# One transformer layer on one core: the diagonal mask moves from TensorE to VectorE, the reciprocal of the row sums from VectorE to GpSimd

## What was changed

In all pairs but the first (`pair.i` > 0) PE no longer issues the fifth matmul of a step; `scores_ready` is signalled by the fourth. DVE adds a 128x128 fp32 block `neg_block` (-3e38 on its diagonal) to the diagonal block of the scores, in place in PSUM, signals a new semaphore `masked`, and `maxima` waits for that. In all pairs DVE's reciprocal is gone; POOL computes it as row sum to the power -1, as soon as `exp_done` has come, and then waits for its own `recip_done` before it multiplies. Three constants more are made by POOL at the start.

```diff
-        N_CONST = 14
+        N_CONST = 17
...
+            const(pool.memset(neg_block[:, :], 0.0))
...
+            const(pool.memset(powers[:, 3 * NT:3 * NT + 1], -1.0))
...
                         split_qk(pair, k, t)
+                        wait_apart(pool, exp_done, pair.step0 + k * SPH + t + 1)
+                        pool.tensor_tensor(inv_sum[:, t % 4:t % 4 + 1], row_sum[:, t % 4:t % 4 + 1],
+                                           powers[:, 3 * NT:3 * NT + 1], ALU.pow).then_inc(recip_done, 1)
                         wait_apart(pool, recip_done, pair.step0 + k * SPH + t + 1)
...
+                by_pe = pair.i == 0
...
-                    pe.matmul(bank, q, k_lo[:, k, half], start=False, stop=c != own)
-
-                bank = ps[:, SCORES + 2 * (t % 2) + own, :]
-                pe.matmul(bank[:, (t % 4) * P:(t % 4 + 1) * P], neg_diag[:, :], ident_b[:, :],
-                          start=False, stop=True).then_inc(scores_ready, 1)
+                    ins = pe.matmul(bank, q, k_lo[:, k, half], start=False, stop=c != own or not by_pe)
+
+                if by_pe:
+                    bank = ps[:, SCORES + 2 * (t % 2) + own, :]
+                    ins = pe.matmul(bank[:, (t % 4) * P:(t % 4 + 1) * P], neg_diag[:, :], ident_b[:, :],
+                                    start=False, stop=True)
+                ins.then_inc(scores_ready, 1)
...
-            def reciprocals(pair, k, t):
+            def mask(pair, k, t):
+
                 n = pair.step0 + k * SPH + t
-                dve.wait_ge(exp_done, n)
-                dve.reciprocal(inv_sum[:, (t - 1) % 4:(t - 1) % 4 + 1],
-                               row_sum[:, (t - 1) % 4:(t - 1) % 4 + 1]).then_inc(recip_done, 1)
+                dve.wait_ge(scores_ready, n + 1)
+                own = ps[:, SCORES + 2 * (t % 2) + t // 4, t % 4 * P:(t % 4 + 1) * P]
+                dve.tensor_tensor(own, own, neg_block[:, :], ALU.add).then_inc(masked, 1)
...
-                dve.wait_ge(scores_ready, n + 1)
+                if pair.i == 0:
+                    dve.wait_ge(scores_ready, n + 1)
+                else:
+                    dve.wait_ge(masked, n + 1 - 2 * SPH)
...
+                        if pair.i > 0:
+                            mask(pair, k, t)
                         maxima(pair, k, t)
-                        if not (pair.i == 0 and k == 0 and t == 0):
-                            reciprocals(pair, k, t)
```

More of the change, by code:

```diff
@@ L74, in layer_kernel @@
         neg_diag = sb("neg_diag", [P, P], BF16)
+        neg_block = sb("neg_block", [P, P])
         ones = sb("ones", [P, P])
@@ L78, in layer_kernel @@
         tie = sb("tie", [P, GROUP])
-        powers = sb("powers", [P, 3 * NT])
+        powers = sb("powers", [P, 3 * NT + 1])
         emb_sb = sb("emb_sb", [P, D])
@@ L198, in layer_kernel @@
         scores_ready = sem("scores_ready")
+        masked = sem("masked")
         max_done = sem("max_done")
@@ L354, in _ @@
             const(pool.memset(powers[:, 2 * NT:3 * NT], 0.5))
+            const(pool.memset(powers[:, 3 * NT:3 * NT + 1], -1.0))
             pool.wait_ge(const_ready, count[0])
-            for m, fill in ((ident, 1.0), (ident_b, 1.0), (neg_diag, NEG)):
+            for m, fill in ((ident, 1.0), (ident_b, 1.0), (neg_diag, NEG), (neg_block, NEG)):
                 const(pool.affine_select(out=m[:, :], in_=m[:, :], compare_op=ALU.not_equal, fill=fill,
@@ L1330, in _ @@
             drain = Pair(8)
-            reciprocals(drain, 0, 0)
             for t in range(T_LAG):
```

## The program it belongs to

```python
dots = jnp.einsum('bhid,bhjd->bhij', q, k) * jnp.exp(temperature)
eye = jnp.eye(n, dtype=bool)
dots = jnp.where(eye, NEG_MAX, dots)
attn = jax.nn.softmax(dots, axis=-1)
out = jnp.einsum('bhij,bhjd->bhid', attn, v)
```

## Where the time went without the edit

| | |
|---|---|
| median of 3 runs | 509.86 us (508.5 to 510.01) |
| the profiled execution, its time | 509.83 us |
| its span | 508.1 us |
| granted TensorE clock, mean | 0.992 of 2.4 GHz |
| PE busy | 485.5 us, 96% of the span |
| DVE busy | 405.3 us, 80% |
| ACT busy | 369.7 us, 73% |
| POOL busy | 238.3 us, 47% |

### Profiler output for the unedited kernel

How to read it: one execution, slowest core, us unless ns; L and a number is a source line. 1 busy time by engine, 2 the same in 40 slices (tenths; PEclk the granted TensorE clock), 3 DMA queues, 4 the chain that set the end, 5 groups by cost and what they waited for, 6 DMA issues and landing times.

```text
span 508.1 us, 10652 instructions
## 1 busy us (share of the span) xinstructions
PE 485.5 (96%) x3584; PEld 396.5 (78%) x3584; DVE 405.3 (80%) x752; ACT 369.7 (73%) x696; POOL 238.3 (47%) x234
## 2 busy tenths in 40 slices
PE   2999999999999999999999999999999999998887
PEld 2955788888888888888888888888888888894564
DVE  5369999878887886788877887788778899988752
ACT  1258788887788778877888788878887887743555
POOL 1102585766356635653266536654664436443000
PEclk9999999999999999999999999999999999997999
DMA  6500029333933493361640783087308730000002
GB/s 238 200 1 0 2 53 213 79 84 78 196 67 83 83 196 65 94 124 43 141 110 10 167 167 84 11 180 153 83 10 182 151 84 0 1 2 1 1 18 68
DMA packets 29608, 44.73 MB, mean 88 GB/s; under 512 B 3328, under 2 KB 21248, under 8 KB 29312
## 3 DMA queue, kind: packets, MB, share of 16 engines
q1 hardware_dynamic: 28992, 44.21, 37.4%
q10 hardware_dynamic: 576, 0.00, 0.1%
HBM read 6.46 MB, written 1.05 MB: 15 GB/s over the span
## 4 chain that ended last, share of the span: by engine, by line
PE 89%; DVE 6%; ACT 2%; DMA 2%; issue 1%; SPq 0%; POOL 0%; DVEq 0%; ACTq 0%
PE ps L688 23%; PE ps L672 21%; PE ps L656 11%; PE ps L657 11%; PE ps L598 5%; PE ps L731 3%; PE ps L593 2%; PE ps L866 2%; PE ps L660 2%; DMA arena<-in_wqkv_rows 2%; PE ps L877 1%; PE ps L568 1%; PE ps L802 1%; DVE pt_lo L1292 1%; DVE neg_max L1304 1%; DVE v_all L1369 1%
## 5 line engine op out<-in xcount | busy, mean ns | idle before, releaser
L425 POOL TENSOR_SCALAR probs<-probs,inv_sum 128x1024 f32<-128x1024 f32 x128 | 144.7, 1131 | 183.3 <-DVE inv_sum L1298 180.6
L1304 DVE TENSOR_REDUCE neg_max<-ps 128x1 f32<-128x1024 f32 x128 | 156.7, 1224 | 63.8 <-PE ps L660 63.7
L980 ACT ACTIVATE pt_hi<-ps 128x512 fp32r<-128x512 f32 x256 | 139.1, 595 | 39.6 <-PE ps L672 39.6
L1292 DVE TENSOR_TENSOR pt_lo<-ps,pt_hi 128x512 fp32r<-128x512 f32 x256 | 162.5, 677 | 1.5 <-ACT pt_hi L980 1.5
L688 PE MATMUL ps<-pt_hi,v_slot 128*128 128x256 f32 x512 | 149.9, 326 | 0.0
L1000 ACT ACTIVATE probs<-ps,neg_max 128x1024 f32<-128x1024 f32 x128 | 142.5, 1113 | 1.5 <-DVE neg_max L1304 0.7
L672 PE MATMUL ps<-ident,probs 128*128 128x128 f32 x1024 | 133.8, 274 | 0.7 <-DVE v_all L1201 0.6
L688 PE MATMUL ps<-pt_lo,v_slot 128*128 128x256 f32 x512 | 127.4, 280 | 0.0
L672 PEld LDWEIGHTS ps<-ident,probs 128*128 128x128 f32 x1024 | 109.9, 140 | 1.3 <-DVE v_all L1201 0.7
L688 PEld LDWEIGHTS ps<-pt_hi,v_slot 128*128 128x128 f32 x512 | 96.5, 188 | 9.7 <-issue 9.7
L688 PEld LDWEIGHTS ps<-pt_lo,v_slot 128*128 128x128 f32 x512 | 97.0, 190 | 8.8 <-issue 8.8
(11 more groups left out here) (149 smaller groups left out, 434.5 us busy)
## 6 DMA issues: line engine op xcount, KB each, us to landing
q_st<-arena SPq DMA_DIRECT2D x28, 256.0 KB, 3.7
k_hi<-arena SPq DMA_DIRECT2D x28, 256.0 KB, 5.1
k_lo<-arena SPq DMA_DIRECT2D x28, 256.0 KB, 5.3
v_slot<-v_all SPq DMA_DIRECT2D x14, 512.0 KB, 3.9
arena<-arena SPq DMA_DIRECT2D x28, 256.0 KB, 5.7
f_sb<-in_f SPq DMA_DIRECT2D x2, 1024.0 KB, 10.6
x<-in_tok SPq DMA_DIRECT2D x2, 512.0 KB, 7.5
w_slot<-in_w_pairs SPq DMA_DIRECT2D x8, 128.0 KB, 2.0
```

The source lines that it names most:

```text
L425: pool.tensor_scalar(probs[:, t % 4, :], probs[:, t % 4, :], inv_sum[:, t % 4:t % 4 + 1], 1.0, ALU.mult, ALU.mult).then_inc(norm_done, 1)
L980: act.activation(dst, ps[:, transposes_bank(t, a, drain), :].rearrange("p (j c) -> p j c", c=P), ACT.Copy).then_inc(hi_done, 1)
L1292: dve.tensor_tensor(pt_lo[at], ps[:, transposes_bank(t, a, drain), :].rearrange("p (j c) -> p j c", c=P), pt_hi[at].bitcast(F32), ALU.subt ...
L1304: dve.tensor_reduce(neg_max[:, t % 4:t % 4 + 1], ps[:, SCORES + 2 * (t % 2):SCORES + 2 * (t % 2) + 2, :].rearrange("p a c -> p (a c)"), AX ...
```

## Expected

PE was taken to bound the kernel, with DVE the bound or level in pair 7. PE's lost mask matmul, -6.9 us, and pair 7's +1.5 gave -5.4 from 509.83, so 504.4 us, range 501.6 to 508.0.

## Timing with the edit

New time over old: 0.9928, so faster.

| | before | after |
|---|---|---|
| median of the runs in one session (us) | 508.50 (507.94 to 510.01, 5 runs) | 504.96 (504.54 to 506.40, 5 runs) |
| ratio, 95% interval | | 0.9928 [0.9909, 0.9948] |
| median in a second session (us) | 509.40 (14 runs) | 505.59 (504.62 to 508.19, 9 runs) |
| ratio, 95% interval | | 0.9916 [0.9890, 0.9941] |
| span of the profiled execution (us) | 508.1 | 504.5 |

The change makes the kernel faster by 3.5 to 3.8 us, 0.7 to 0.8%, and both intervals leave out 1. The forecast was 504.4 us, which is 5.4 us under the time that it started from. So the time came out close and the sign is right, but about a third of the gain is missing in the whole times. Where it went is the subject of the rest.

A forecast was written before the change was run, and what follows sets the result against it.

The forecast's parts named there:

- PE loses 0.07 us in 98 steps: Pairs 1 to 6 and first two steps of pair 7: dropping the mask matmul shortens PE's chain, 6.9 us in all.
- DVE's need of 2.65 and a cover of 0.11: Steps without work: DVE with the mask needs 2.65 us against PE's 2.76, so the mask costs nothing outside pair 7.
- slow-mask rival: DVE becomes the bound everywhere; mask to maximum 0.43 to 0.50 us has chance 0.09, slower than that 0.07.
- the formula: With m from mask's start to maximum's, steps without work in pairs 1 to 6 each grow by m - 0.43 us.
- Pair 7, +1.5 us from (0,2) to (1,7): Nothing hides DVE's mask there: 41.9 us against 40.4 before, so 13 steps get 1.5 us longer.
- POOL's power costs nothing outside pair 0: POOL's 0.73 us more a step costs nothing there: the power waits for ACT, sooner, and PE needs the tile three steps on.
- Pair 0: just enough, taken as nothing: Four powers make 2.9 us against 2.3 spare and about 1 us of earlier start on POOL; cost taken as nothing.
- 0.6 us once: Pair 0: upper bound on the cost of POOL's added powers, the lower bound being nothing.
- DVE without the reciprocal: DVE's queue loses 0.07 us a step; in pair 0 worth 0 to 0.3 us in all, taken as nothing.
- The weight load: Rival: the transposes' first load, 0.140 us, must be waited out once the mask matmul is gone; 518 us, chance 0.06.
- a sign named for it: Idle time on PE's weight loads ahead of the transposes would show the weight-load rival.
- POOL late: Rival: the power takes 1 us, not 0.55, making POOL late by 2.4 us in pair 0; 506.8 us, chance 0.10.

The follow-up runs named there:

- the mask twice: The changed kernel with VectorE adding the mask in two halves, one behind the other, in pairs 1 to 7: 520.42 us against 511.13 for before, ratio 1.0178.

## Afterwards

### Why the prediction was right, and where it was not

**PE loses 0.07 us in 98 steps.** Right. Pairs 1 to 6 are 6.84 us shorter, 0.071 a step. The forecast put the row of the chain above the 56 ns that the Trainium skill ("TensorE: Matmul & The Clock Gate", section "Back-to-back issue gap") lists for a matmul of 128 columns; by that figure these pairs would have given an estimated 96 x 0.056 = 5.4 us. That section calls the figure one for isolated matmuls and gives some 81 ns for a stream of them with weight loads, by which it would be an estimated 7.8. The measured 0.071 lies between the two, and the measurement decides for the row.

**DVE's need of 2.65 and a cover of 0.11.** Right, with 2.67 and 0.09; that the steps without work hide the mask is shown by the kernel without it, and the cover by the mask twice. The mask took 0.30 and 0.03 to the maximum; the instruction in place in PSUM behaves like its nearest row. The slow-mask rival had its slope right too: the doubled mask lengthened steps without work by 0.24 where the formula gives 0.22.

**Pair 7, +1.5 us from (0,2) to (1,7).** Right in kind, too large by half a microsecond: 41.46 against 41.9, that is +1.0. The four steps from (0,2) went to 3.05 each, where the sum has 3.08, and (1,2) to (1,3) shrank to 3.84 where it has 4.37. There two normalising instructions took 0.60 us in place of 1.15: they met less of POOL's work, the same mechanism as in pair 0 with the other sign. The last two steps took 5.55 where the sum has 5.3: it went by DVE's 2.65 there, and PE's 2.76 was the longer. The first two steps of the pair, counted as a gain of 0.14, took 5.84 us where they took 5.65 before. In both profiles of after DVE stood idle for 0.4 us ahead of the mask of (0,1) with the scores already there; no other kernel of the study shows it, and with pair 0's reciprocals on VectorE, where nothing in pair 7 is changed, the step is 0.35 shorter. What DVE waited for was not settled.

**POOL's power costs nothing outside pair 0.** Nearly right. With the mask still on PE the reciprocal's move lengthened pairs 1 to 6 by 0.45 us, and the cause stays open; with the mask on DVE it shortened them by 1.0. The forecast says that the power comes "sooner in the step" and that the sums of two halves stand behind it on POOL, but it did not ask when PE needs these sums once the mask holds the reciprocal back.

**Pair 0: just enough, taken as nothing.** This is the step that failed. Pair 0's own steps got 0.52 us longer. The bound that stood in the text, 0.6 us once, was nearer, but for another reason. The forecast asked when PE needs POOL's tile; the tile was done 0.45 us before (76.70 against 77.15), so "just enough" held. The late POOL ran into DVE's normalising. The text knew that normalising "shares time with POOL" and used it for pair 7 alone.

**DVE without the reciprocal** was taken as -0.07 a step with no value outside pair 7. The move was worth 1.0 us in pairs 1 to 6 as well, in step (1,2), but through POOL, as said above; in the other steps of these pairs the 0.07 us made no difference.

**The rivals.** The weight load did not lose its cover, though a sign named for it came: the transposes' loads stand behind 19.8 us of idle time in all, against 1.3 before. Before, 34.5 us of idle time stood ahead of the mask's load; in after, in a step without work the load starts at 294.23, 0.22 us ahead of its matmul at 294.45, so nothing is waited out and the chain has no hole. Of POOL late, the sign is the 3.1 us put down to POOL in the same line, in six places; in each the multiplication of that tile had ended 2.2 to 3.9 us before, and in pair 0's one PE's matmul itself waited for DVE's low part. So PE waited for no tile of POOL's. A power took 0.55 us, 3.7 times DVE's 0.15 for the reciprocal and not about twice.

**The sum.** By stages -6.84 + 0.52 + 1.21 = -5.1, where the text has -5.4. That is nearer than its parts are: pair 0 was half a microsecond too low, and pair 7's 13 steps half a microsecond too high, so part of it is luck. Whole times show -3.5 and -3.8; the second interval reaches to -5.6 us, the first to -4.6. What is left between stages and whole times was not settled. The parts outside the stages vary by as much: the first maximum came between 31.8 and 34.1 us, and the time from the last maximum to the end was 61.9 to 65.2 us with clock falls in different places. Between the span and the whole time lay 1.68 to 1.84 us in each of the 81 executions that the experiments have of kernels with pair 7's mask on PE, before among them; of the 35 of kernels without it there, 16 have 2.0 to 2.9, three of the 14 of after among them. So a part of what is missing comes with taking pair 7's mask off PE; its cause was not looked for. That the forecast's time of 504.4 came so near owes something to luck, namely to its start, 509.83 us, which lies in the slower of the two groups of before.

### What to carry to other kernels

When work moves to an engine that is not the bound, count its spare time in each stage and not once for the kernel: here the same 0.33 us was free in 96 steps and cost 2.6 us in 16, and leaving those 16 as they were gave another 2.0 us by stages, beside the change's 4.8. When two moves are made together, ask what one does to the other: the reciprocal's move was worth nothing alone and 1.35 us behind the mask's. Ask of a helper engine not only who waits for its results but whose instructions it will run beside. And compare stages by one instruction that each step has; that repeats to some hundredths of a microsecond where whole times scatter by one or two.

### What the runs showed of the hardware

- A 128x128 fp32 addition on VectorE that reads and writes the same PSUM block took 0.30 us, and an instruction that waits for it started 0.33 behind its start. A second one in place did the same (0.33 and 0.33).
- A timeline of DVE without idle time can still hold slack: in after the mask started at the low parts' end, with the reciprocal put back it started 0.06 earlier, and the step stayed at 2.76.
- Two normalising instructions on VectorE took 0.59 us with POOL idle or near the end of its multiplication, and 1.41 when they started 0.04 behind the start of one of 1.12; a POOL power of 128x1 beside them did not lengthen them (0.59).
- The granted clock fell to 0.50 between 32.7 and 36.1 us in one of two profiled executions of the same kernel and not in the other, after the same 6.71 us of busy PE in 8.
